# A masked three-attention transformer block: a new order of the stages, and masked scores in 32x32 tiles

## The chip, the cores and the metric

One core of a Trainium2 chip runs one program. The metric is the device time of one execution in microseconds: lower is better. The kernel before was timed three times: 1247.29 us median, 1241.07 to 1249.92 us.

## The reference

For 128 sequences of 64 tokens of width 128, 16 heads of width 8:

```
x = x + mha(x, x, mask0)            # f = 0: keys beyond a length are masked
x = x + mha(x, ctx, mask1)          # f = 1
x = x + relu(x @ W1 + b1) @ W2 + b2
# f = 2: attention on ctx with distance decay, causal
s  = q k^T / sqrt(8);  p = softmax(s, causal)
d  = sqrt((sum(p) - cumsum(p)) * |i - j|)
s  = s * clip(exp(-softplus(gamma) * d), 1e-5, 1e5)
x  = layernorm(x + softmax(s, causal) v Wo)
out = layernorm(x + relu(x @ W1' + b1') @ W2' + b2')
```

All of it is float32. The masks are 64x64 per sequence, one byte an element.

## The kernel before

The tokens are cut into 16 **groups** of 512 (8 sequences). Everything a group needs is cut into some 190 **stages** with names such as `S.0.2` (scores of attention 0, part 2 of 4): `Q`, `K`, `V` project, `KM` spreads the keys by head on GpSimd, `MASK` turns mask bytes into a bf16 bias on ScalarE, `S` makes scores on TensorE, `MAX` and `SUB` on VectorE take the row maximum away, `T` transposes on TensorE, `PX` is the exponential on ScalarE while it leaves PSUM, `PV` multiplies by the values on TensorE, `N` normalises on VectorE, `OT` and `OP` finish the attention; `H` and `Y` are the feed-forward; `X1`, `LN`, `NX`, `X2T`, `X3` the layer norms. The decay attention (f = 2) has a longer chain: `COPY`, `MAX.2`, `SUB.2` (GpSimd), `E1`, `D2` (a scan on VectorE), `PM` (GpSimd), `LG`, `D3`, `MAX2`, `SUB2` (GpSimd), then `T`. `get.X` empties the bank of stage X from PSUM, on ScalarE or VectorE.

The order of all this is written out by hand as three lists. `FILL` starts the first groups; `STEADY` is one **turn** and is repeated for the turns of `TURNS`; `DRAIN` ends the last groups. A stage has an **age** from `AGE_WORDS`: in turn t it works on group t - age, so that a turn touches nine ages. Only the order within one engine counts: every engine walks `PROGRAM`, takes the stages that are its own in that order, and waits at each for the semaphores of what it reads or overwrites. TensorE, VectorE, ScalarE, GpSimd and SP's DMA queue are five such in-order queues. A turn has 65 stages on TensorE, 53 on VectorE, 50 on ScalarE, 16 on GpSimd and 5 DMAs; it begins on TensorE with `PV.2.2`.

Buffers that set waits: the score banks `s_ps` are single, so that an `S` waits for the `SUB` (f < 2) or `COPY` (f = 2) of the `S` before it; `t_ps` has two halves; two banks `m_ps` are used in turn by all other TensorE stages, so that each of them waits for the emptying of the last but one; `ss` and `pt` have three buffers.

An `S` stage of f < 2 (line 487 on) writes a 128x1024 block: 128 rows are two sequences of 64 queries, the columns four rows of four heads with 64 keys. The mask goes in first, as bf16 matmuls of a 0/1 matrix `spread` with the bias: bias rows are packed 32 to a row group, so one round (`h = 0`, line 492) places queries 0 to 31 and a second round (`h = 1`) accumulates queries 32 to 63, eight 32x64 tiles each. Then eight float32 matmuls in 32x64 tiles add the scores (line 512). An `S` stage of f = 2 works in 32x32 tiles: 16 bf16 matmuls for the causal mask in one round (line 500) and 16 float32 matmuls (line 520), on 256 columns each where `p` is odd and on 128 where it is even. In the trace a float32 matmul leaves two records.

Of the kernel before, what the change touches and what calls it, by code (L numbers as in the profile page):

```python
# [5 lines left out]
NB, SEQ, D, H, DK, DFF = 128, 64, 128, 16, 8, 512  # L6
# [3 lines left out]
ROWS = 4  # L10
QH = H // ROWS
# [6 lines left out]
for _n, _w in (("q0", D), ("k0", D), ("v0", D), ("o0", D), ("q1", D), ("k1", D), ("v1", D), ("o1", D),  # L18
# [7 lines left out]
LOW = SEQ // 2  # L26
WIDTH = (LOW, SEQ)
C_IDENT, C_HEAD, C_SPREAD, C_CAUSAL, C_DIST, C_CARRY = 0, 128, 132, 260, 356, 452
# [18 lines left out]
FILL = (  # L47
# [151 lines left out]
    "OUT",  # L199
    "STORE",  # L200
)
TURNS = range(8, 16)


def parse(word):
# [35 lines left out]
def build(nc, x, ctx_in, mask0, mask1, weights, vecs, rows, gam, consts, out):  # L241
# [3 lines left out]
    with ExitStack() as ctx:  # L245
        def sb(name, shape, dt=F32):
            return ctx.enter_context(nc.sbuf_tensor(name, [P] + shape, dt))
# [8 lines left out]
        V = sb("V", [len(VECS)])  # L256
# [481 lines left out]
        def _(dve):  # L738
            v = nc.vector
# [290 lines left out]
```

## Time and profile before

| | before |
|---|---|
| median of three runs | 1247.29 us |
| profiled execution | 1250.48 us, span 1248.7 us |
| mean granted TensorE clock | 0.941 |
| TensorE busy | 1035.8 us (83%), 23584 matmul and 23584 weight-load records |
| VectorE busy | 845.1 us (68%) |
| ScalarE busy | 775.9 us (62%) |
| GpSimd busy | 608.6 us (49%) |

The span is from the first to the last instruction. A busy share is an average over a filling, a steady and a draining stretch, which have different limits; on an in-order engine the idle time before an instruction belongs to what that instruction waited for. Matmuls overlap at their ends, so a stage's cost to TensorE is read from its start to the start of the next stage.

### The profile page before, as it was taken

The page shows a single profiled execution, that of the slowest core. Times are in us where ns is not written, and L with a number is a line of the kernel's source. Part 1 is how long each engine was busy: PE and PEld are TensorE (multiplying, and loading weights), DVE is VectorE, ACT ScalarE, POOL GpSimd, SP SyncE. Part 2 cuts the span into 40 slices and gives each one's busy share as a digit, 9 for nine tenths or more (in the row PEclk, how much of TensorE's full clock was granted, in tenths as well). Part 3 has the DMA queues.
Part 4 walks back from the last instruction along what each step waited for, and adds up shares of the span by engine and source line. Part 5 has one row for each costly group of instructions (what it writes and reads, how often), then busy time and mean ns, then how long its engine had stood idle before and what let it go on. Part 6 is the DMA issues. An engine that isn't in the chain of part 4 may idle for free. (4 is left out here: it accounts for less than half of the span.)

```text
span 1248.7 us, 53555 instructions
## 1 busy us (share of the span) xinstructions
PE 1035.8 (83%) x23584; PEld 623.3 (50%) x23584; DVE 845.1 (68%) x1436; ACT 775.9 (62%) x1219; POOL 608.6 (49%) x504
## 2 busy tenths in 40 slices
PE   5796778879898988989898898988889898877664
PEld 3453545545554555555554555555555555544332
DVE  3454767767876868777676777777777777776552
ACT  3345565856757667666666667675767667664651
POOL 4025352653646454545555454454735556454750
PEclk9897999999999989989899999999999999999777
DMA  4100000000000001000000000000010000000000
GB/s 146 35 13 7 3 24 11 15 25 2 16 24 15 25 3 37 2 15 24 15 24 15 24 2 29 11 16 24 24 29 3 20 15 4 2 12 3 10 5 14
DMA packets 18899, 23.15 MB, mean 19 GB/s; under 512 B 1648, under 2 KB 14320, under 8 KB 18544
## 3 DMA queue, kind: packets, MB, share of 16 engines
q1 hardware_dynamic: 18672, 19.74, 5.2%
q8 instruction: 190, 3.11, 1.0%
q14 instruction: 37, 0.30, 0.1%
HBM read 15.54 MB, written 4.19 MB: 16 GB/s over the span
## 5 line engine op out<-in xcount | busy, mean ns | idle before, releaser
L728 ACT ACTIVATE pt<-t_ps 128x512 f32<-128x512 f32 x352 | 193.5, 594 | 100.0 <-PE t_ps L535 98.8
L951 POOL TENSOR_SCALAR km<-kx,const 128x512 f32<-128x512 f32 x192 | 130.6, 699 | 206.9 <-PE s_ps L520 112.4
L535 PE MATMUL t_ps<-const,ss 128*128 128x128 f32 x1408 | 203.8, 288 | 26.9 <-issue 13.0
L771 DVE TENSOR_REDUCE mx<-s_ps 128x16 f32<-128x1024 f32 x128 | 155.9, 1218 | 97.3 <-PE s_ps L512 95.3
L535 PEld LDWEIGHTS t_ps<-const,ss 128*128 128x128 f32 x1408 | 163.9, 147 | 90.0 <-issue 87.2
L914 POOL TENSOR_TENSOR ex<-sm,mxa 128x512 f32<-128x512 f32 x64 | 96.0, 1500 | 208.5 <-DVE mxa L796 208.0
L930 POOL TENSOR_TENSOR ex<-ex,distg 128x512 f32<-128x512 f32 x64 | 111.5, 1743 | 127.4 <-DVE rtot L806 127.3
L558 PEld LDWEIGHTS m_ps<-vb,pt 128*32 128x32 f32 x10240 | 112.3, 113 | 119.3 <-issue 118.8
L558 PE MATMUL m_ps<-vb,pt 128*32 128x18 f32 x10240 | 127.9, 189 | 49.1 <-issue 27.2
L779 DVE TENSOR_TENSOR ss<-s_ps,mx 128x1024 f32<-128x1024 f32 x128 | 155.6, 1215 | 8.3
L940 POOL TENSOR_TENSOR ss<-te,mxb 128x512 f32<-128x512 f32 x64 | 116.6, 1822 | 59.7 <-DVE mxb L817 47.8
L690 ACT ACTIVATE hT<-m_ps,V 128x512 f32<-128x512 f32 x128 | 87.6, 687 | 75.5 <-PE m_ps L605 74.7
L827 DVE RECIPROCAL rz<-m_ps 128x16 f32<-128x16 f32 x192 | 47.7, 249 | 114.7 <-PE m_ps L558 105.7
L803 DVE TENSOR_TENSOR_SCAN ex<-const,ex 128x528 f32<-128x528 f32 x64 | 121.6, 1900 | 4.4 <-ACT ex L708 4.4
L612 PE MATMUL m_ps<-hT,W 128*128 128x512 f32 x256 | 116.7, 598 | 0.3 <-ACT hT L690 0.3
L932 POOL TENSOR_TENSOR ex<-ex,rtot 128x512 f32<-128x512 f32 x64 | 107.8, 1685 | 5.0
L660 ACT ACTIVATE vb<-m_ps 64x512 f32<-64x512 f32 x96 | 60.5, 630 | 71.4 <-PE m_ps L456 70.6
L512 PE MATMUL s_ps<-km,qT 32*64 32x256 f32 x2048 | 89.6, 392 | 7.7 <-issue 6.7
L812 DVE SCALAR_TENSOR_TENSOR te<-te,sm 128x512 f32<-128x512 f32 x64 | 64.5, 1010 | 37.6 <-ACT te L718 37.4
L492 PE MATMUL s_ps<-mask_bias,spread 32*64 32x256 bf16 x2048 | 57.6, 286 | 33.2 <-DVE ss L779 22.4
L605 PE MATMUL m_ps<-x2T,W 128*128 128x512 f32 x128 | 76.8, 691 | 3.5 <-issue 1.9
L708 ACT ACTIVATE ex<-ex 128x512 f32<-128x512 f32 x64 | 53.6, 839 | 41.3 <-POOL ex L914 41.0
(86 smaller groups left out, 1620.5 us busy)
## 6 DMA issues: line engine op xcount, KB each, us to landing
cT<-ctx_in SPq DMA_DIRECT2D x16, 256.0 KB, 2.9
xA<-x SPq DMA_DIRECT2D x16, 256.0 KB, 2.9
mask_in<-mask SPq DMA_DIRECT2D x32, 128.0 KB, 2.7
out<-yo SPq DMA_DIRECT2D x16, 256.0 KB, 3.0
W<-weights SPq DMA_DIRECT2D x1, 1536.0 KB, 8.8
const<-consts SPq DMA_DIRECT2D x1, 832.0 KB, 10.0
W<-weights SPq DMA_DIRECT2D x1, 192.0 KB, 2.5
const<-consts SPq DMA_DIRECT2D x1, 178.0 KB, 3.8
```

Source lines behind the costliest of these rows:

```text
L535: last = tr(t_ps[:, q, j * P:(j + 1) * P], ss[t % SS][:, c:c + P], ident)
L558: last = mm(o[:, m * VW:(m + 1) * VW], weights_t, vb[f][:, n, m, :], start=True, stop=True)
L612: last = mm(bank[:, :], w(f"w2_{l}")[:, c * P:(c + 1) * P], hT[l][:, c, :], start=c == 0, stop=c == CHUNKS - 1)
L728: A(pt[t % PT][:, 4 * q:4 * q + 4, :], t_ps[:, q, :].rearrange("p (m t) -> p m t", m=4), ACT.Exp).then_inc(probs_ready, 2 if short else 1)
L771: v.tensor_reduce(out=mx[:, f, :].rearrange("p (r j) -> p r j", r=ROWS), in_=heads(s_ps[:, :, 0:QH * SEQ]), op=ALU.max, axis=AX.X).then_in ...
L779: v.tensor_tensor(ss[t % SS][:, :].rearrange("p (r j k) -> p r j k", r=ROWS, k=SEQ), heads(s_ps[:, :, 0:QH * SEQ]), mx[:, f, :].rearrange( ...
L803: v.tensor_tensor_scan(e, carry[u % 2][:, flat], e, 0.0, ALU.mult, ALU.add).then_inc(scan_done, 1)
L914: g_.tensor_tensor(ex[k][u // 2 % ES][:, :, 0:WIDTH[k]], by_head(sm[k], k), mxa[:, k, :, None].broadcast_to([P, H, WIDTH[k]]), ALU.subtrac ...
L930: g_.tensor_tensor(e, e, distg[k][:, :, :], ALU.mult).then_inc(dist_done, 1)
L932: g_.tensor_tensor(e, e, rtot[:, k, :, None].broadcast_to([P, H, WIDTH[k]]), ALU.mult).then_inc(scaled_done, 1)
L940: g_.tensor_tensor(by_head(ss[t % SS], k), by_head(te[k], k), mxb[:, k, :, None].broadcast_to([P, H, WIDTH[k]]), ALU.subtract).then_inc(su ...
L951: last = g_.tensor_scalar(km[f][:, j, :], kx[f][:, :], head_rows[:, j:j + 1], 1.0, ALU.mult, ALU.mult)
```

## The change

All masked scores go in 32x32 tiles: an `S` stage of f < 2 places its mask with 16 bf16 matmuls in one round (no second, accumulating round) and adds the scores with 16 float32 matmuls in place of 8, as f = 2 does. The `spread` matrix shrinks from 2x64 to 32 columns, and the table of constants with it. `STEADY`, `FILL`, `DRAIN` and the ages are new: a turn touches eight ages, `STEADY` runs for turns 7 to 15 (before: 8 to 15), and its first stage on TensorE is `T.2.1`. The number of stages of each engine is the same, and so is every other instruction.

```diff
-C_IDENT, C_HEAD, C_SPREAD, C_CAUSAL, C_DIST, C_CARRY = 0, 128, 132, 260, 356, 452
+C_IDENT, C_HEAD, C_SPREAD, C_CAUSAL, C_DIST, C_CARRY = 0, 128, 132, 164, 260, 356
...
 STEADY = (
-    "MASK.1 get.Q.1 PV.2.2 Q.1 D2.2.1 LG.2.0 PV.2.3 S.1.0 OT.2 get.OT.2 N.2.2 V.2 S.1.1 N.2.3 OP.2 MAX.1.0 K.0 "
-    "SUB.1.0 MAX.1.1 X1 get.V.2 LG.2.1 T.1.0 S.2.2 T.1.1 get.OP.2 D3.2.0 SUB.1.1 LN.0.0 D3.2.1 PX.1.0 S.2.3 PV.1.0 "
-    "COPY.2.2 LN.0.1 get.K.0 COPY.2.3 PX.1.1 NX.0 N.1.0 S.1.2 X2T LOADM.1 PM.2.1 K.2 get.X2T get.K.2 MAX2.2.0 "
-    "MAX.1.2 MASK.0 SUB.1.2 MAX.2.2 PV.1.1 get.H.1.0 H.1.0 N.1.1 S.1.3 T.1.2 VL PV.1.2 PX.1.2 T.2.0 S.0.0 H.1.1 "
-    "T.1.3 MAX.1.3 get.VL E1.2.2 PX.2.0 SUB.1.3 LOADM.0 H.1.2 KM.2 SUB2.2.0 get.H.1.1 PX.1.3 STORE PV.1.3 SUB.2.2 "
-    "MAX2.2.1 N.1.2 MAX.0.0 PV.2.0 KM.1 OT.1 SUB.0.0 get.H.1.2 N.1.3 get.OT.1 N.2.0 D2.2.2 S.0.1 get.H.1.3 H.1.3 OUT "
-    "OP.1 Y.1 SUB.2.3 E1.2.3 V.1 MAX.0.1 get.OP.1 X3 T.0.0 get.V.1 MAX.2.3 PX.0.0 LN.1.1 LOADC PX.0.1 PM.2.2 S.0.2 "
-    "T.0.1 get.Y.1 PX.2.1 PV.0.0 T.2.1 SUB.0.1 H.0.0 H.0.1 LOADX LN.1.0 H.0.2 MAX.0.2 NX.1 N.0.0 get.H.0.0 SUB2.2.1 "
-    "PM.2.3 get.H.0.1 H.0.3 get.H.0.2 KM.0 get.H.0.3 SUB2.2.2 D2.2.3 T.0.2 SUB.0.2 D3.2.2 Y.0 MAX2.2.2 S.0.3 Q.0 "
-    "LG.2.2 Q.2 PV.0.1 S.2.0 T.0.3 get.Y.0 PX.0.2 SUB.2.0 LG.2.3 S.2.1 get.Q.0 MAX.0.3 PV.0.2 get.Q.2 PV.0.3 V.0 "
-    "SUB.0.3 K.1 D3.2.3 OT.0 COPY.2.0 PX.0.3 SUB.2.1 N.0.1 MAX.2.0 N.0.2 COPY.2.1 E1.2.0 PV.2.1 SUB2.2.3 get.V.0 "
-    "get.K.1 OP.0 T.2.2 get.OT.0 T.2.3 PM.2.0 MAX.2.1 N.0.3 MAX2.2.3 D2.2.0 E1.2.1 PX.2.2 PX.2.3 N.2.1 get.OP.0")
+    "T.2.1 S.1.0 D2.2.0 V.1 MAX.1.0 K.0 get.Q.0 V.0 T.2.3 SUB.1.0 D2.2.1 N.2.1 N.2.2 S.1.1 PX.2.1 MAX.1.1 get.V.1 "
+    "N.2.3 PV.2.1 E1.2.1 PM.2.0 PV.2.2 PM.2.1 T.1.0 PV.2.3 get.K.0 V.2 SUB.1.1 PV.1.0 get.V.0 PX.2.3 S.1.2 N.1.0 "
+    "LG.2.0 D3.2.0 PX.1.0 get.V.2 MAX.1.2 LG.2.1 OT.2 T.1.1 SUB2.2.0 K.1 SUB.1.2 S.2.2 get.OT.2 OP.2 VL MAX2.2.0 "
+    "LOADX get.K.1 PX.1.1 D3.2.1 COPY.2.2 get.VL OUT X1 T.2.0 get.OP.2 S.2.3 PX.2.0 LN.0.1 COPY.2.3 LN.0.0 T.1.2 "
+    "PV.2.0 S.1.3 get.X2T get.K.2 X2T K.2 MAX.2.2 NX.0 E1.2.2 H.1.0 get.H.1.0 PX.1.2 PV.1.1 get.H.1.1 N.2.0 LOADM.0 "
+    "PX.1.3 S.0.0 H.1.1 T.1.3 E1.2.3 MASK.1 MAX.1.3 SUB.1.3 PV.1.2 MAX.2.3 get.H.1.2 PV.1.3 STORE get.OT.1 LOADC "
+    "get.H.1.3 KM.2 PX.0.0 N.1.1 MAX.0.0 get.H.0.0 S.0.1 SUB.0.0 PX.0.1 N.1.2 LG.2.2 H.1.2 T.0.0 OT.1 get.H.0.1 "
+    "get.H.0.2 N.1.3 D2.2.2 MAX.0.1 SUB.2.2 SUB.0.1 H.1.3 get.H.0.3 get.OP.1 MAX.0.2 N.0.0 SUB.0.2 MASK.0 SUB.2.3 "
+    "PX.0.2 D2.2.3 OP.1 S.0.2 PM.2.2 LN.1.1 PV.0.0 H.0.0 LG.2.3 D3.2.2 PX.0.3 T.0.1 MAX.0.3 H.0.1 S.0.3 get.Y.1 Y.1 "
+    "MAX2.2.1 SUB.0.3 LN.1.0 MAX2.2.2 H.0.2 H.0.3 X3 KM.1 T.0.2 PM.2.3 get.Q.2 NX.1 COPY.2.0 SUB2.2.1 get.Y.0 Y.0 "
+    "T.0.3 KM.0 PV.0.1 PV.0.2 LOADM.1 Q.2 PV.0.3 N.0.1 S.2.0 N.0.2 OT.0 S.2.1 SUB2.2.2 D3.2.3 N.0.3 MAX.2.0 MAX2.2.3 "
+    "SUB.2.0 OP.0 get.OT.0 COPY.2.1 T.2.2 Q.0 SUB2.2.3 E1.2.0 get.OP.0 MAX.2.1 Q.1 SUB.2.1 PX.2.2 get.Q.1")
 FILL = (
 ...
-TURNS = range(8, 16)
+TURNS = range(7, 16)
...
-        spread = sb("spread", [2, SEQ], BF16)
+        spread = sb("spread", [LOW], BF16)
...
                     if f < 2:
-                        for h in range(2):
-                            for r in range(ROWS):
-                                row = slice(32 * r, 32 * r + 32)
-                                for s in range(2):
-                                    mm(s_ps[64 * s:64 * s + 64, r, 0:QH * SEQ]
-                                       .rearrange("p (j k) -> p j k", k=SEQ), spread[row, h, :],
+                        for r in range(ROWS):
+                            row = slice(32 * r, 32 * r + 32)
+                            for s in range(2):
+                                for h in range(2):
+                                    at = 64 * s + LOW * h
+                                    mm(s_ps[at:at + LOW, r, 0:QH * SEQ]
+                                       .rearrange("p (j k) -> p j k", k=SEQ), spread[row, :],
                                        bias[f][row, h, 2 * p + s, None, :].broadcast_to([32, QH, SEQ]),
-                                       start=h == 0, stop=False)
+                                       start=True, stop=False)
...
-                            for s in range(2):
-                                t0 = (2 * p + s) * SEQ
-                                last = mm(s_ps[64 * s:64 * s + 64, r, 0:QH * SEQ]
+                            for b in range(4):
+                                t0 = (2 * p + b // 2) * SEQ
+                                last = mm(s_ps[32 * b:32 * b + 32, r, 0:QH * SEQ]
                                           .rearrange("p (j k) -> p j k", k=SEQ),
-                                          qT[f][32 * r:32 * r + 32, t0:t0 + SEQ],
+                                          qT[f][32 * r:32 * r + 32, t0 + LOW * (b % 2):t0 + LOW * (b % 2) + LOW],
                                           km[f][32 * r:32 * r + 32, :, t0:t0 + SEQ], start=False, stop=True)
```

## Rows read from the trace of the kernel before

**Rows 1.** Busy times by stretch: the fill, twelve full turns, the drain, one turn.

```profile
core 0: us, PE busy (x) PEld busy (x) DVE busy (x) ACT busy (x) POOL busy (x), PEclk, DMA share, GB/s
0.00:249.20 249.20, 193.75 (x4415) 117.49 (x4416) 141.63 (x217) 133.23 (x207) 98.11 (x108) 0.92 0.10 32
249.20:1109.00 859.80, 752.12 (x17610) 454.61 (x17610) 630.85 (x1068) 575.79 (x906) 442.84 (x355) 0.97 0.06 16
1109.00:1248.70 139.70, 89.90 (x1560) 51.19 (x1560) 72.64 (x153) 66.86 (x107) 67.64 (x43) 0.81 0.03 9
470.30:541.30 71.00, 63.73 (x1481) 38.77 (x1483) 52.34 (x90) 48.47 (x77) 36.61 (x30) 0.95 0.07 18
```

**Rows 2.** Timeline of TensorE in that turn: start, length, instruction, records, idle before and releaser.

```profile
476.41 0.42 PE L492 MATMUL s_ps<-mask_bias,spread 32*64 32x256 bf16 x16 [1.08 <-DVE ss L779]
...
484.72 0.61 PE L558 MATMUL m_ps<-vb,pt 128*32 128x18 f32 x45 [0.53 <-issue]
...
527.65 0.71 PE L520 MATMUL s_ps<-km,qT 32*32 32x256 f32 x27 [0.47 <-issue]
...
531.54 0.62 PE L558 MATMUL m_ps<-vb,pt 128*32 128x18 f32 x29 [2.16 <-issue]
...
540.25 1.06 PE L535 MATMUL t_ps<-const,ss 128*128 128x128 f32 x8 [0.81 <-issue]
```

**Rows 3.** Busy times, columns as in rows 1, between two successive mid-stage stops of TensorE.

```profile
456.54:460.48 3.94, 1.88 (x127) 1.31 (x126) 1.68 (x3) 1.54 (x2) 0.39 (x1) 0.83 0.02 4
527.65:531.54 3.89, 1.73 (x126) 1.22 (x127) 1.68 (x3) 1.54 (x2) 1.11 (x2) 0.90 0.02 4
600.09:603.71 3.62, 1.79 (x126) 1.27 (x126) 1.67 (x3) 1.54 (x2) 0.39 (x1) 0.83 0.02 5
```

**Rows 4.** DMA queues of the page: packets, MB, share of 16 engines' span.

```profile
q8 instruction: 190, 3.11, 1.0%
```

**Rows 5.** Timeline of TensorE: one score stage of f < 2, and the stage after it.

```profile
644.21 0.42 PE L492 MATMUL s_ps<-mask_bias,spread 32*64 32x256 bf16 x16
644.45 0.61 PE L512 MATMUL s_ps<-km,qT 32*64 32x256 f32 x16
645.00 1.12 PE L605 MATMUL m_ps<-x2T,W 128*128 128x512 f32 x2
```

**Rows 6.** The same view: one score stage of f = 2 with odd p, and the next.

```profile
814.58 0.33 PE L500 MATMUL s_ps<-causal,spread 32*32 32x256 bf16 x16
814.70 0.91 PE L520 MATMUL s_ps<-km,qT 32*32 32x256 f32 x32
815.54 0.43 PE L558 MATMUL m_ps<-vb,pt 128*32 128x18 f32 x26
```

**Rows 7.** Groups of instructions by line and shape, whole run: count, busy, mean ns, idle before.

```profile
L771 DVE TENSOR_REDUCE mx<-s_ps 128x16 f32<-128x1024 f32 x128 | 155.9, 1218 | 97.3 <-PE s_ps L512 95.3
L779 DVE TENSOR_TENSOR ss<-s_ps,mx 128x1024 f32<-128x1024 f32 x128 | 155.6, 1215 | 8.3
L951 POOL TENSOR_SCALAR km<-kx,const 128x512 f32<-128x512 f32 x192 | 130.6, 699 | 206.9 <-PE s_ps L520 112.4 <-PE s_ps L512 86.0 <-ACT kx L651 8.1
L512 PE MATMUL s_ps<-km,qT 32*64 32x256 f32 x2048 | 89.6, 392 | 7.7 <-issue 6.7 <-ACT qT L649 1.1
L660 ACT ACTIVATE vb<-m_ps 64x512 f32<-64x512 f32 x96 | 60.5, 630 | 71.4 <-PE m_ps L456 70.6
L520 PE MATMUL s_ps<-km,qT 32*32 32x256 f32 x1024 | 33.3, 399 | 3.3 <-issue 3.3
L702 ACT ACTIVATE sm<-s_ps 128x1024 f32<-128x1024 f32 x32 | 32.7, 1022 | 17.3 <-PE s_ps L520 17.3
L865 DVE BATCH_NORM_STATS2 st<-m_ps 128x6 f32<-128x128 f32 x128 | 28.3, 284 | 12.0 <-PE m_ps L584 6.1 <-PE m_ps L591 5.9
L812 DVE SCALAR_TENSOR_TENSOR te<-te,sm 128x512 f32<-128x512 f32 x32 | 23.8, 743 | 34.8 <-ACT te L718 34.6
L869 DVE BATCH_NORM_AGGREGATE mv<-st 128x2 f32<-128x6 f32 x128 | 11.6, 153 | 0.0
```

More of the change, by code:

```diff
@@ L34 @@
 STEADY = (
[12 rows of a table removed]
-FILL = (
[59 rows of a table removed]
-DRAIN = (
[74 rows of a table removed]
-AGE_WORDS = (
-    "LOADX",
[15 rows of a table removed]
[12 rows of a table added]
+FILL = (
[58 rows of a table added]
+DRAIN = (
[58 rows of a table added]
+AGE_WORDS = (
[15 rows of a table added]
     "OUT",
@@ L500, in _ @@
                                 mm(s_ps[32 * b:32 * b + 32, r, 0:QH * WIDTH[k]]
-                                   .rearrange("p (j k) -> p j k", k=WIDTH[k]), spread[row, 0, 0:32],
+                                   .rearrange("p (j k) -> p j k", k=WIDTH[k]), spread[row, :],
                                    causal16[row, None, both[k]].broadcast_to([32, QH, WIDTH[k]]),
@@ L746, in _ @@
             dve.wait_ge(const_loaded, 16)
-            v.tensor_copy(spread[:, :, :].rearrange("p a b -> p (a b)"),
-                          const[:, C_SPREAD:C_SPREAD + 2 * SEQ]).then_inc(setup_dve, 1)
+            v.tensor_copy(spread[:, :], const[:, C_SPREAD:C_SPREAD + LOW]).then_inc(setup_dve, 1)
             v.tensor_copy(causal16[:, :], const[:, C_CAUSAL:C_CAUSAL + LOW + SEQ]).then_inc(setup_dve, 1)
@@ L1005 @@
     low = part % LOW
-    for h in range(2):
-        consts[part, C_SPREAD + SEQ * h + LOW * h + low] = 1.0
+    consts[part, C_SPREAD + low] = 1.0
     ahead = np.concatenate([low[:, None] - np.arange(LOW), LOW + low[:, None] - np.arange(SEQ)], axis=1)
```

279 rows, old and new, of tables (AGE_WORDS, DRAIN, FILL) are left out of this document.

## The prediction, on record before the result was known

> **What bounds the kernel now.** I read the busy times by stretch first. Over the twelve full turns TensorE is busy 752.12 of 859.8 us, VectorE 631, ScalarE 576 and GpSimd 443 [rows 1]. A full turn lasts 71.65 us; 62.7 of it are TensorE's work, 9.0 it idles, and no other engine comes near: TensorE's work and its stops make the time. Its 65 stages take 62.7 / 65 = 0.96 us each, which I use below as the cover that one stage gives. Fill and drain are looser, 193.75 of 249.2 us and 89.90 of 139.7.
>
> Next I read TensorE's timeline in one turn, which idles 71.00 - 63.73 = 7.27 us [rows 1]. The reader should see two kinds of stop. Some stand at the head of a stage and are waits for another engine: 1.08 us at S.1.1 (behind SUB.1.0) and 0.81 us at T.2.3 (behind PX.2.2) [rows 2]. The others break a stage after 19 of 64 matmuls, 5 of 32, or 99 of the 128 of PV.0.2 and PV.0.3, where the code waits for nothing: 0.53 + 0.47 + 2.16 = 3.16 us, named "issue". So I counted what runs between two such stops: 127 + 126, 126 + 127 and 126 + 126 matmul and weight-load records [rows 3], three times the same. And the DMA queue for instructions moved 3.11 MB in 190 packets [rows 4]; TensorE's 47168 records are 248 for each packet. I take it that TensorE's program comes in blocks of about 253 records, and that a block takes 3.62 to 3.94 us to be there, even where its records are busy for only 1.73 to 1.88 us [rows 3]. Stages dense in records (a PV has 128, an S of f < 2 has 64) run into it. The granted clock in these stretches is 0.83 to 0.90, against 0.97 over the full turns: part of them runs at the lower of the two levels, 1.2 and not 2.4 GHz.
>
> **Part 1: the tiles.** The trace holds the new form already: an S stage of f = 2 with odd p has 16 bf16 and 16 float32 matmuls in 32x32 tiles on 256 columns, which every S of f < 2 becomes. From its start to the next stage's it takes 815.54 - 814.58 = 0.96 us [rows 6]; the old form takes 645.00 - 644.21 = 0.79 [rows 5]. The mask part does get shorter, 0.12 us for 0.24. But 32 float32 records then run for 0.91 us where 16 ran for 0.61, and in the groups 33.3 / 32 = 1.04 us a stage stand against 89.6 / 128 = 0.70 [rows 7]. So a stage gets 0.17 us longer. Eight a turn are +1.36 us on the engine that is the bound. Ends: 0.34 - 0.12 = +0.22 us a stage, and -0.11 if what draws out the 32 records does not act here.
>
> By the Trainium skill's page "TensorE: Matmul & The Clock Gate", section "Measured speedup vs the span model", the tiles of a pack overlap but for about 4 ns each. By that rule 16 tiles would cost about what 8 do and the stage would lose its mask round; 0.91 against 0.61 us speaks against it for float32.
>
> **Part 2: the records.** An S of f < 2 goes from 32 matmuls and 32 loads to 48 and 48, so a turn gets 8 x 32 = 256 more, one block more where it had 11.5. What that costs depends on where dense stages meet. A run of stages has their number times 0.96 us, and wants 3.8 us for each 253 records. Old: S.2.0, T.0.3, S.2.1, PV.0.2, PV.0.3 and V.0 hold 528 records in 5.8 us and want 7.9. New: S.1.1, PV.2.1, PV.2.2, T.1.0, PV.2.3, V.2, PV.1.0 and S.1.2 hold 720 in 7.7 and want 10.8; PV.0.1, PV.0.2, Q.2, PV.0.3, S.2.0, OT.0 and S.2.1 hold 588 in 6.7 and want 8.8. Low end: one block more at the mean loss, 3.16 / 11.5 = +0.3 us a turn. High end: the stops grow as what is missing does. Two smaller old runs (S.2.2 to S.1.2 with 400 records, VL to S.0.0 with 328) make it 2.1 + 1.2 + 1.1 = 4.4 us, one more new one (PV.1.2 to S.0.1, 352) 3.1 + 2.1 + 2.4 = 7.6, and 3.16 x 7.6 / 4.4 = 5.5, so +2.3. I take +1.0, below the middle, since a wait for an engine and a stop for a block can share their time.
>
> By the Trainium skill's page "Runtime: NRT & Kernel Launch", section "Instruction fetch mechanics", programs are fetched in blocks of 256 instructions and the fetch is hidden behind issue. The count agrees with rows 3; the hiding doesn't, by the 2.16 us of rows 2. By that rule this term is 0.
>
> **Part 3: the order.** Every stage is moved, so I read the new turn queue by queue.
> - S.1.1 gets V.1, K.0, V.0 and T.2.3 ahead of it (3.8 us) and had OT.2 and V.2 (1.9), against MAX.1.0 and SUB.1.0, 1.22 + 1.22 us: the 1.08 goes. T.2.3 gets seven stages behind T.2.2 and had none: the 0.81 goes.
> - V.0 has K.0 alone (0.96) behind V.1, and needs the bank that get.V.1 empties in 2 x 0.63 us and a handover: +0.4. S.2.2 has OT.2, T.1.1 and K.1 (2.9) against D3.2.0, MAX.1.2 and SUB.1.2, 0.74 + 2.43: +0.3. S.1.3 needs COPY.2.3 (1.02), on ScalarE behind LN.0.1, which waits for LN.0.0 (4 x 0.28 + 4 x 0.15) after X1; four stages (3.8) against some 4.2 with the small steps: +0.4 [rows 7].
> - GpSimd: KM.2 (4 x 0.70 us) goes ahead of SUB.2.2 and waits for S.2.3; behind it queue SUB.2.2, then E1.2.2, get.H.1.0 and PX.1.2 on ScalarE. Between S.2.3 and H.1.0 lie six stages, 5.8 us, so this is covered; without the cover H.1.0 would wait.
> - ScalarE: LG.2.1 stands ahead of get.OT.2, and so of OP.2, and waits for PM.2.1 on GpSimd: covered by some 1 us.
> - SP: the five loads and stores of a turn are issued at least half a turn ahead of their readers, at a DMA share of 0.06: nothing; a late load would show at Q.0, K.1 or MASK. The smaller spread and constants are set-up, under the first mask's load.
>
> That is -1.9 and +1.1, of which half should fall into the block stops of the same stages (all three lie beside the run of 720): -1.4 a turn. Ends: -1.9 and a further -1.5 if the 2.2 us that I have not named shrink too; and +1.0, since my reading has every other engine on time.
>
> **The sum.** +1.36 + 1.0 - 1.4 = +0.96 us a turn, times 12 is +11.5. Outside lie 32 of the 128 stages, 5.4 us, half under waits: +2.7. For the rest of fill and drain 0 (the first S of groups 3 to 15 keep their places in TensorE's queue), with 12 us either way. Together +14 on a profiled execution of 1250.48 us (span 1248.7); the median is 3.2 us below it, and 1247.29 + 14 = **1261 us**.
>
> **The rivals.**
> - The order wins: the named waits go, the new ones hide, the unnamed ones shrink, the added block costs its low end. 1.36 + 0.3 - 1.9 - 1.5 = -1.7 a turn, -21 + 3: **1229 us**. It decides from a gain at waits of 1.7 us a turn on. For it: S.1.1 and T.2.3 recur and clearly get cover; against: three new short ones. Chance 0.28.
> - Tiles and blocks in full: 8 x 0.22 + 2.3 - 0.7 = +3.4 a turn, +40 + 5: **1292 us**. The run of 720 records speaks for it; that the waits can share the stops, against. Chance 0.12.
> - The added block is hidden, 12 us less than my forecast: **1249 us**. It is what "Runtime: NRT & Kernel Launch" would have. Chance 0.12.
> - The tiles do what they are meant to, 0.11 us shorter a stage and not 0.17 longer: 128 x 0.28 = 36 us less, **1225 us**. Rows 6 speak against it; it is the span model of "TensorE: Matmul & The Clock Gate". Chance 0.05.
> - My forecast, 1261 give or take 12: 0.43.
>
> **How the numbers follow.** A measurement of this kernel tells about 1% from no change: faster is below 1235, slower above 1260. Faster: 0.28 + 0.05 less 0.02 for the first one's upper end, 0.31. Same: 0.12 and 0.18 of the forecast, 0.30. Slower: 0.25 of the forecast, 0.12 and 0.02, 0.39. The range 1218 to 1284 leaves out some 0.1 on either side; the likeliest case alone gives 1249 to 1273.
>
> **What would show it.** In the trace after: an S of f < 2 takes 0.96 us to the next stage; stops inside a stage stand about 253 records apart, some 4 us a turn of them, in the two runs named; no idle microsecond at S.1.1 and T.2.3; instruction packets go up by 16, to 206. I am wrong in the tiles if an S stays at 0.79 us; wrong in the records if the stops inside stages don't grow; wrong in the order if TensorE idles 2 us a turn less, or more, than the 9.0 + 1.0 - 1.4 = 8.6 of the sum.

## The result: 1200 us, faster by 3.7%, and outside the range

| | before | after |
|---|---|---|
| median | 1246.13 us (four runs, 1241.07 to 1249.92) | 1200.01 us (four runs, 1191.11 to 1206.67) |
| ratio | 1 | 0.963, interval 0.955 to 0.971 |
| profiled execution | 1250.48 us, span 1248.7 us | 1191.11 us, span 1189.3 us |
| mean granted TensorE clock | 0.941 | 0.958 |

The forecast was 1261 us in a range of 1218 to 1284; the rival in which the order wins stood at 1229. The time came out below both. The profiled execution of after is the shortest of its four, 8.9 us below their median, so what its trace saves is a little more than what the median saves.

From the page of the changed kernel: the busy time of each engine, the granted clock of TensorE in 40 slices, and the DMA queue for instructions (packets, MB, share).

```profile
PE 1019.8 (86%) x25632; PEld 623.7 (52%) x25632; DVE 847.3 (71%) x1436; ACT 769.1 (65%) x1219; POOL 601.4 (51%) x504
...
PEclk8998999999999999999999999999989999989876
...
q8 instruction: 206, 3.38, 1.1%
```

TensorE has 2048 matmul records more than before (23584) and yet is busy 16 us less (1035.8 before). The packets are 206, as counted in advance. VectorE, ScalarE and GpSimd are busy for what they were, within 8 us.

Busy times of the changed kernel by stretch, with the columns of [rows 1]: fill, twelve full turns, drain.

```profile
0.00:220.80 220.80, 180.63 (x4687) 108.75 (x4688) 140.02 (x213) 126.33 (x197) 93.02 (x105) 0.95 0.11 36
220.80:1049.20 828.40, 745.71 (x19221) 459.86 (x19219) 631.17 (x1070) 572.64 (x910) 440.48 (x356) 0.98 0.06 17
1049.20:1189.30 140.10, 93.47 (x1726) 55.06 (x1726) 76.12 (x156) 70.09 (x112) 67.89 (x43) 0.81 0.03 9
```

Against [rows 1] the fill is 28.4 us shorter, the twelve turns 31.4 us, the drain the same. Almost half of the gain is in a stretch that the prediction set to 0. In the turns TensorE idles 828.4 - 745.7 = 82.7 us where it idled 107.7, and it is busy 6.4 us less although it got 8 x 12 longer score stages.

TensorE's timeline in one turn of the changed kernel (start, length, instruction, records, idle before and releaser).

```profile
557.40 0.70 PE L424 MATMUL m_ps<-xL,W 128*128 128x512 f32 x1 [0.72 <-issue]
...
561.00 0.31 PE L483 MATMUL s_ps<-causal,spread 32*32 32x256 bf16 x9 [0.25 <-issue]
...
565.99 0.33 PE L475 MATMUL s_ps<-mask_bias,spread 32*32 32x256 bf16 x16
566.12 0.90 PE L495 MATMUL s_ps<-km,qT 32*32 32x256 f32 x32
566.95 1.15 PE L438 MATMUL m_ps<-W,cT 128*64 128x64 f32 x32
...
569.63 1.15 PE L438 MATMUL m_ps<-W,xA 128*64 128x64 f32 x32 [0.47 <-ACT vb L643]
570.71 1.09 PE L518 MATMUL t_ps<-const,ss 128*128 128x128 f32 x8
571.74 0.33 PE L475 MATMUL s_ps<-mask_bias,spread 32*32 32x256 bf16 x16
...
575.96 0.38 PE L541 MATMUL m_ps<-vb,pt 128*32 128x18 f32 x24 [0.68 <-issue]
576.27 1.15 PE L438 MATMUL m_ps<-W,cT 128*64 128x64 f32 x32
577.35 0.74 PE L541 MATMUL m_ps<-vb,pt 128*32 128x18 f32 x64
578.27 0.29 PE L475 MATMUL s_ps<-mask_bias,spread 32*32 32x256 bf16 x6 [0.17 <-DVE ss L761]
579.84 0.31 PE L475 MATMUL s_ps<-mask_bias,spread 32*32 32x256 bf16 x10 [1.28 <-issue]
```

What the prediction said of single stages is all here. S.1.0 takes 566.95 - 565.99 = 0.96 us to the next stage, the figure of [rows 6]. V.0 waits 0.47 us for the emptying of V.1 (forecast 0.4). T.2.3 (570.71) and S.1.1 (571.74) follow without a gap, where [rows 2] had 0.81 and 1.08 us. The stops inside stages lie in the two runs named: 0.72 and 0.25 us in the run from PV.0.1 to S.2.1, 0.68 and 1.28 us in the run of 720 records; between the last two run 24 + 32 + 64 + 6 = 126 matmul records, as in [rows 3]. So the reading of the parts was good, and the total was not.

### The profile page after: what moved, and what is told of

Read it like the earlier page. It is cut to its first block and busy times, and to the rows that moved or that the text cites. A ratio compares the mean times of both kernels' runs of the same rounds, so it can differ in the third digit from the quotient of the medians.

```text
span 1189.3 us, 57651 instructions
## 1 busy us (share of the span) xinstructions
PE 1019.8 (86%) x25632; PEld 623.7 (52%) x25632; DVE 847.3 (71%) x1436; ACT 769.1 (65%) x1219; POOL 601.4 (51%) x504
## 5 line engine op out<-in xcount | busy, mean ns | idle before, releaser
L518 PE MATMUL t_ps<-const,ss 128*128 128x128 f32 x1408 | 196.3, 282 | 17.6 <-ACT pt L711 6.2
L896 POOL TENSOR_TENSOR ex<-sm,mxa 128x512 f32<-128x512 f32 x64 | 107.0, 1671 | 134.0 <-DVE mxa L778 134.0
L922 POOL TENSOR_TENSOR ss<-te,mxb 128x512 f32<-128x512 f32 x64 | 104.7, 1637 | 125.3 <-DVE mxb L799 99.0
L541 PEld LDWEIGHTS m_ps<-vb,pt 128*32 128x32 f32 x10240 | 109.8, 112 | 80.1 <-issue 77.8
L541 PE MATMUL m_ps<-vb,pt 128*32 128x18 f32 x10240 | 126.3, 188 | 29.1 <-issue 23.6
L495 PE MATMUL s_ps<-km,qT 32*32 32x256 f32 x4096 | 123.7, 389 | 11.8 <-issue 11.0
L785 DVE TENSOR_TENSOR_SCAN ex<-const,ex 128x528 f32<-128x528 f32 x64 | 116.5, 1821 | 18.3 <-ACT ex L691 18.1
L914 POOL TENSOR_TENSOR ex<-ex,rtot 128x512 f32<-128x512 f32 x64 | 99.7, 1557 | 5.0
L588 PE MATMUL m_ps<-x2T,W 128*128 128x512 f32 x128 | 76.9, 692 | 5.3 <-ACT x2T L667 2.5
L643 ACT ACTIVATE vb<-m_ps 64x512 f32<-64x512 f32 x96 | 60.6, 632 | 31.3 <-PE m_ps L438 30.3
L595 PEld LDWEIGHTS m_ps<-hT,W 128*128 128x128 f32 x256 | 46.1, 190 | 54.8 <-issue 51.5
L685 ACT ACTIVATE sm<-s_ps 128x512 f32<-128x512 f32 x64 | 51.9, 811 | 34.6 <-PE s_ps L503 34.5
L778 DVE TENSOR_REDUCE mxa<-sm 128x16 f32<-128x512 f32 x64 | 60.1, 939 | 19.5 <-ACT sm L685 19.5
```

The source lines that it names most:

```text
L495: last = mm(s_ps[32 * b:32 * b + 32, r, 0:QH * SEQ] .rearrange("p (j k) -> p j k", k=SEQ), qT[f][32 * r:32 * r + 32, t0 + LOW * (b % 2):t0 ...
L518: last = tr(t_ps[:, q, j * P:(j + 1) * P], ss[t % SS][:, c:c + P], ident)
L541: last = mm(o[:, m * VW:(m + 1) * VW], weights_t, vb[f][:, n, m, :], start=True, stop=True)
L595: last = mm(bank[:, :], w(f"w2_{l}")[:, c * P:(c + 1) * P], hT[l][:, c, :], start=c == 0, stop=c == CHUNKS - 1)
L785: v.tensor_tensor_scan(e, carry[u % 2][:, flat], e, 0.0, ALU.mult, ALU.add).then_inc(scan_done, 1)
L896: g_.tensor_tensor(ex[k][u // 2 % ES][:, :, 0:WIDTH[k]], by_head(sm[k], k), mxa[:, k, :, None].broadcast_to([P, H, WIDTH[k]]), ALU.subtrac ...
```

## The experiments

The first four test which half of the change does what; two ask where the gain of the order comes from; the rest test waits, records and the clock. Each is compared with the kernel before on the same chip, whose median there was 1249.65 us (experiments 1 to 4), 1251.66 (5 to 8) and 1249.01 (9 and 10). The changed kernel stood beside a median of 1246.13, so a difference between its 1200.01 us and an experiment can be off by the 3 to 6 us between these medians: by the ratios the experiments stand 2 to 5 us lower against it.

**1. The order alone.** The kernel before, with the new lists, ages and turns; its score stages stay in 32x64 tiles.

```diff
 STEADY = (
-    "MASK.1 get.Q.1 PV.2.2 Q.1 D2.2.1 LG.2.0 PV.2.3 S.1.0 OT.2 get.OT.2 N.2.2 V.2 S.1.1 N.2.3 OP.2 MAX.1.0 K.0 "
+    "T.2.1 S.1.0 D2.2.0 V.1 MAX.1.0 K.0 get.Q.0 V.0 T.2.3 SUB.1.0 D2.2.1 N.2.1 N.2.2 S.1.1 PX.2.1 MAX.1.1 get.V.1 "
...
-TURNS = range(8, 16)
+TURNS = range(7, 16)
```

> The new order of the stages with the old tiles (masks of f < 2 in two rounds of 32x64 tiles). Theory A, the order carries the gain and the tiles cost: 128 score stages go back from 0.96 to 0.79 us, 22 us less than the changed kernel, and its added block a turn goes, some 6 us: about 1172 us, ratio 0.94. Theory B, the tiles carry the gain: the time returns to 1230 us or more, ratio 0.99 or above.

Measured: 1168.68 us, ratio 0.935 (0.930 to 0.940): 81 us faster than before, and 31 us faster than the whole change. Its stretches:

```profile
0.00:222.90 222.90, 176.14 (x4238) 106.69 (x4239) 139.74 (x213) 126.23 (x197) 92.75 (x105) 0.95 0.11 36
222.90:1028.10 805.20, 728.27 (x17686) 450.28 (x17684) 627.37 (x1070) 571.58 (x911) 439.36 (x357) 0.98 0.06 17
1028.10:1170.70 142.60, 93.70 (x1662) 54.28 (x1662) 75.84 (x156) 69.80 (x112) 67.53 (x43) 0.80 0.03 9
```

The instructions are those of before. Of the 78 us between the two spans, 26.3 are the fill and 54.6 the twelve turns; the drain gives 2.9 back. In the turns TensorE idles 30.7 us less and is also busy 23.9 us less, with the same matmuls.

**2. The tiles alone.** The changed kernel with the old lists.

```diff
-TURNS = range(7, 16)
+TURNS = range(8, 16)
```

> The old order with the new 32x32 tiles. Theory A: 22 us for the score stages and some 6 for added instruction blocks, so about 1274 us, ratio 1.02. Theory B, the tiles carry the gain: about 1210 us, ratio 0.97. Theory C, TensorE's waits hide it: ratio within 1% of 1.

Measured: 1285.01 us, ratio 1.028 (1.023 to 1.033). Its stretches:

```profile
0.00:253.50 253.50, 201.46 (x4824) 121.58 (x4825) 139.48 (x216) 132.08 (x206) 98.80 (x108) 0.88 0.10 31
253.50:1144.40 890.90, 774.22 (x19188) 467.06 (x19188) 632.72 (x1068) 577.77 (x907) 437.09 (x354) 0.96 0.06 16
1144.40:1285.70 141.30, 92.49 (x1625) 52.56 (x1624) 72.72 (x153) 66.52 (x107) 65.05 (x43) 0.79 0.03 9
```

The tiles cost 35.4 us by the medians; under the new order they cost 1200.01 - 1168.68 = 31.3 us. The prediction's terms for tiles, added block and the stages outside the full turns sum to (1.36 + 1.0) x 12 + 2.7 = 31.0. That half of the sum is right.

**3. One round for the masks, old tiles for the scores.** The changed kernel, with its float32 scores as eight 32x64 tiles again.

```diff
-                            for b in range(4):
-                                t0 = (2 * p + b // 2) * SEQ
-                                last = mm(s_ps[32 * b:32 * b + 32, r, 0:QH * SEQ]
+                            for s in range(2):
+                                t0 = (2 * p + s) * SEQ
+                                last = mm(s_ps[64 * s:64 * s + 64, r, 0:QH * SEQ]
```

> The changed kernel with the masks in one round of 32x32 tiles and the scores back in eight 32x64 tiles. Theory A, 16 float32 tiles are what lengthens the stage: a score stage of f < 2 takes some 0.68 us (0.79 less one mask round of 0.11), 0.28 less than the changed kernel's, and half its added records go: about 1160 us, ratio 0.93. Theory B, a change of tile shape inside the stage empties the array: 0.8 us or more a stage, about 1175 us, ratio 0.943. Theory C, records and not tiles lengthen it: 0.85 us.

Measured: 1178.06 us, ratio 0.943 (0.938 to 0.947). TensorE's timeline of one such stage and the next:

```profile
633.59 0.33 PE L475 MATMUL s_ps<-mask_bias,spread 32*32 32x256 bf16 x16
633.85 0.69 PE L495 MATMUL s_ps<-km,qT 32*64 32x256 f32 x16
634.47 0.74 PE L541 MATMUL m_ps<-vb,pt 128*32 128x18 f32 x64
```

The stage takes 634.47 - 633.59 = 0.88 us, less than the 0.96 of the change and more than the old 0.79 [rows 5, 6]. The mask is down in 0.33 us, but where the tile shape changes the scores begin 0.26 us behind its start (0.24 behind two rounds, 0.12 where both have the new shape), and they run for 0.69 us where they ran for 0.61. So the single round earns nothing as long as the scores keep their shape: 128 stages x 0.09 = 11.5 us longer than experiment 1 by this row, and 1178.06 - 1168.68 = 9.4 by the medians (1174.59 to 1179.94 us against 1166.04 to 1172.46). The float32 tiles and their records make the other 22 us of the 31.

**4. Fewer records.** The changed kernel with the PV stages of f < 2 as 16 matmuls of 64 columns of weights in place of 32 of 32, which takes 512 records, loads included, out of a turn.

```diff
+                            if f < 2:
+                                for s in range(2):
+                                    last = mm(bank[64 * s:64 * s + 64, m * VW:(m + 1) * VW],
+                                               pt[t % PT][:, m, 64 * s:64 * s + 64], vb[f][:, 2 * p + s, m, :],
+                                               start=True, stop=True)
+                                continue
```

> The changed kernel with each PV stage of f < 2 as 16 matmuls of 64 columns in place of 32 of 32 columns: 512 matmul and weight-load records fewer a turn of 3200, two instruction blocks. Theory A, stops inside a stage are TensorE waiting for its next block of instructions: they fall from some 63 us to under 35, and the time by 20 to 35 us, to about 1172 us, ratio 0.94. Theory B, these stops have another cause: they stay, the time stays within 1% of 1200 us, or grows where 64 columns overlap less.

Measured: 1177.65 us, ratio 0.942 (0.938 to 0.947), 22 us less than the changed kernel. The PV group of the changed kernel, with the scores beside it, and the same groups here (busy, mean ns, idle before and its releasers):

```profile
L541 PE MATMUL m_ps<-vb,pt 128*32 128x18 f32 x10240 | 126.3, 188 | 29.1 <-issue 23.6 <-ACT pt L711 2.9 <-DVE on L811 1.4
L495 PE MATMUL s_ps<-km,qT 32*32 32x256 f32 x4096 | 123.7, 389 | 11.8 <-issue 11.0 <-ACT qT L632 0.6
```

```profile
L535 PE MATMUL m_ps<-vb,pt 128*64 128x18 f32 x4096 | 140.8, 213 | 4.8 <-issue 3.7 <-ACT pt L717 0.5 <-ACT vb L649 0.3
L495 PE MATMUL s_ps<-km,qT 32*32 32x256 f32 x4096 | 120.9, 390 | 3.1 <-issue 2.6 <-ACT qT L638 0.5
...
L547 PE MATMUL m_ps<-vb,pt 128*32 128x18 f32 x2048 | 26.3, 189 | 8.9 <-issue 5.0 <-ACT pt L717 2.6 <-DVE on L817 0.9
```

The 10240 records of PV are 4096 and 2048 here. Its matmuls are busy longer (140.8 + 26.3 against 126.3 us), but the "issue" time ahead of them goes from 23.6 to 3.7 + 5.0 us, and ahead of the scores, which the edit doesn't touch, from 11.0 to 2.6. The stops belong to the stream of instructions and not to a stage. The full turns of this kernel, columns as in [rows 1]:

```profile
227.50:1035.60 808.10, 756.02 (x16150) 485.51 (x16148) 644.48 (x1070) 571.78 (x911) 438.34 (x357) 1.00 0.06 17
```

The granted clock is 1.00 to two digits, where the changed kernel has 0.98: with the stops, most of the time at the lower level went too.

**5 and 6. The turn's list alone.** All turns, the first and last too, walk `STEADY`; `FILL` and `DRAIN` are not used. Once in the changed kernel (5), once in the kernel before (6).

```diff
-PROGRAM = placed(FILL) + [(stage, turn - AGES[stage]) for turn in TURNS
-                          for stage in map(parse, STEADY.split())] + placed(DRAIN)
+PROGRAM = [(stage, turn - AGES[stage]) for turn in range(GROUPS + 9) for stage in map(parse, STEADY.split())
+           if 0 <= turn - AGES[stage] < GROUPS]
```

> The changed kernel without the hand-written lists for filling and draining: the list of a full turn is run for all turns, and stages of groups that do not exist are left out. The fill of the changed kernel was 28 us shorter than before (249.2 to 220.8 us). Theory A, that gain lies in the list of a turn, which the fill only follows: the time stays within 1.5% of 1200 us. Theory B, it lies in the special list: the time grows by 25 us or more, to 1225 us or above, ratio 0.98.

> The kernel before with its list of a full turn run for all turns, in place of its lists for filling and draining. Theory A, the old turn's waits are also the fill's: within 1.5% of 1246 us, ratio 0.985 to 1.015. Theory B, the old fill list was itself the bad part: the time falls by 20 us or more, ratio below 0.985.

Measured: 1208.40 us, ratio 0.966 (0.960 to 0.971), and 1248.66 us, ratio 0.997 (0.993 to 1.000). Each is within 1% of its own kernel with the lists, so most of the gain is not in how `FILL` was written out. It is not all of it: by the starts of TensorE's stages the new order is 243.8 - 229.3 = 14.5 us ahead of the old at the 180th stage, where it is 23 ahead with the lists. The changed kernel reaches that stage 9.5 us later without its list than with it (219.8 us), in one trace each.

**7. S.1.1 further ahead.** In the changed kernel S.1.1 goes right behind K.0, ahead of V.0 and T.2.3, about where it stood.

```diff
-    "T.2.1 S.1.0 D2.2.0 V.1 MAX.1.0 K.0 get.Q.0 V.0 T.2.3 SUB.1.0 D2.2.1 N.2.1 N.2.2 S.1.1 PX.2.1 MAX.1.1 get.V.1 "
+    "T.2.1 S.1.0 D2.2.0 V.1 MAX.1.0 K.0 S.1.1 get.Q.0 V.0 T.2.3 SUB.1.0 D2.2.1 N.2.1 N.2.2 PX.2.1 MAX.1.1 get.V.1 "
```

> The changed kernel with one stage moved in the list of a turn: S.1.1 stands behind S.1.0, V.1 and K.0, with two stages of cover as before the change, in place of four. Theory A, a wait at one place costs what its missing cover is: TensorE idles about 0.9 us at S.1.1 in each of nine turns, less the 0.47 us that V.0 then no longer waits: +4 to +8 us, about 1206 us. Theory B, what is lost there is given back by later waits: within 2 us of the changed kernel, and the idle time only changes its place.

Measured: 1207.95 us, ratio 0.968 (0.962 to 0.973). The interval overlaps that of the changed kernel, so the wait of S.1.1 by itself is worth less than this measurement can tell: 0.5% by the ratios, if anything. In its trace S.1.1 waits 6.1 us in the twelve full turns, where the changed kernel has 0.6, and V.0 nothing, where it has 4.3: the wait has mostly changed its place.

**8. The new order, the old tiles, the fewer records.** Experiment 1 with the edit of experiment 4.

> New order, old tiles, and each PV of f < 2 as 16 matmuls of 64 columns: the two changes that helped alone. If they add, 1169 us less the 22 us that fewer records gave the changed kernel: about 1147 us, ratio 0.918. If the block stops of the order-only kernel (64.9 us) overlap with its other waits: about 1158 us, ratio 0.927.

Measured: 1158.73 us, ratio 0.927 (0.923 to 0.931), the shortest of all: 41 us less than the changed kernel. Its full turns:

```profile
219.90:1012.90 793.00, 739.57 (x14613) 474.96 (x14612) 645.35 (x1070) 572.46 (x911) 439.05 (x357) 1.00 0.06 17
```

The fewer records save 10 us here and 22 in experiment 4. In both, the wide PV makes TensorE 10 to 11 us busier in the full turns (756.0 - 745.7, 739.6 - 728.3) and its idle time falls to 52 or 53 us (808.1 - 756.0, 793.0 - 739.6): from 82.7 in the changed kernel, but from 76.9 in experiment 1. The two gains overlap, they don't add.

**9. Work that nobody needs.** The kernel before with three more transposes on TensorE ahead of T.2.3, into the half of `t_ps` that T.2.3 then overwrites: it adds 48 transposes, 273 ns each at the median, where TensorE had waited.

```diff
+                    if (f, p) == (2, 3) and t and TAILS.order[t - 1] == (("T", 2, 2), g):
+                        wait(pe, probs_ready, 2 * t - 2)
+                        pe.nop(nofuse=True)
+                        for j in range(3):
+                            tr(t_ps[:, 1, j * P:(j + 1) * P], ss[t % SS][:, (4 + j) * P:(5 + j) * P], ident)
```

> The kernel before with three transposes of no use added in front of T.2.3, into the half of its PSUM tile that T.2.3 overwrites next: work for TensorE in the 0.81 us that it waits there in each turn. Nothing is moved. Theory A, the lower clock is granted after stretches in which TensorE does little, and half the order's gain in the full turns is that less work runs at it: time at the lower level in the full turns (54.6 us of 861) falls by 15 us or more, and the kernel gets faster by 5 to 12 us although it does more, ratio 0.99 to 0.996. Theory B, this wait has no part in it: the same within 3 us, or slower by what does not fit in the wait.

Measured: 1243.95 us, ratio 0.995 (0.992 to 0.998). It does more and takes 0.5% less, though the interval reaches to 0.2%. Span and mean granted clock of the profiled executions, before and here:

```profile
core 0: 1248.7 us, clock 0.941
```

```profile
core 0: 1241.4 us, clock 0.958
```

Over all executions the mean clock is 0.944 for the kernel before (23 of them) and 0.953 here (12). The full turns of this trace, columns as in [rows 1]:

```profile
245.00:1104.00 859.00, 747.38 (x17684) 452.75 (x17683) 632.73 (x1071) 575.64 (x906) 441.30 (x357) 0.98 0.06 16
```

In them TensorE is busy 4.7 us less, with the useless transposes counted, but idles 859.0 - 747.4 = 111.6 us in place of 107.7. Between the starts of the same stages the twelve turns take 859.2 us and those of before 861.3, so they hold some 2 of the 7.3 us by which this execution is shorter; 4.4 are there at the 180th stage, in the fill.

**10. One wait alone, in the old order.** The kernel before with S.1.1 behind K.0, so that SUB.1.0 has time.

```diff
-    "MASK.1 get.Q.1 PV.2.2 Q.1 D2.2.1 LG.2.0 PV.2.3 S.1.0 OT.2 get.OT.2 N.2.2 V.2 S.1.1 N.2.3 OP.2 MAX.1.0 K.0 "
-    "SUB.1.0 MAX.1.1 X1 get.V.2 LG.2.1 T.1.0 S.2.2 T.1.1 get.OP.2 D3.2.0 SUB.1.1 LN.0.0 D3.2.1 PX.1.0 S.2.3 PV.1.0 "
+    "MASK.1 get.Q.1 PV.2.2 Q.1 D2.2.1 LG.2.0 PV.2.3 S.1.0 OT.2 get.OT.2 N.2.2 V.2 N.2.3 OP.2 MAX.1.0 K.0 "
+    "SUB.1.0 S.1.1 MAX.1.1 X1 get.V.2 LG.2.1 T.1.0 S.2.2 T.1.1 get.OP.2 D3.2.0 SUB.1.1 LN.0.0 D3.2.1 PX.1.0 S.2.3 PV.1.0 "
```

> The kernel before with one stage moved: S.1.1 stands behind OT.2, V.2, OP.2 and K.0 (four stages of cover) and no longer behind OT.2 and V.2. Theory A, the wait of 0.85 us a turn at S.1.1 goes, and that alone: 7 to 10 us faster, ratio 0.992 to 0.994. Theory B, MAX.1.1 and SUB.1.1 come later by the same and S.2.2 waits in its place: within 3 us of before.

Measured: 1258.88 us, ratio 1.005 (1.003 to 1.008): slower by 0.5%. TensorE's waits over the whole run (us in total, times, longest), before and here, and one of the new waits in the timeline:

```profile
PE s_ps L492 <- DVE ss L779: 22.4, 20, 2.8
...
PE m_ps L584 <- DVE xT L854: 2.1, 9, 0.3
```

```profile
PE m_ps L584 <- DVE xT L854: 18.0, 9, 2.2
PE s_ps L492 <- DVE ss L779: 14.9, 13, 2.8
...
480.14 0.63 PE L584 MATMUL m_ps<-const,xT 128*128 128x128 f32 x4 [2.16 <-DVE xT L854]
```

The wait for SUB got 7.5 us shorter. But S.1.1 now ends later, MAX.1.1 on VectorE with it, and get.OP.2 queues behind MAX.1.1; X1 on TensorE needs get.OP.2 and now waits 2 us in nine turns, where that wait was 2.1 us over the whole old run. The repair of one wait in this order made another that is larger.

## Why the prediction was wrong

**Right: the tiles and the records.** The stage takes 0.96 us; the added block and the tiles together cost 31 to 35 us where the sum had 31.0 (experiments 1 and 2). By the stretches it is (890.9 - 859.8) / 12 = 2.6 us a turn in the old order and (828.4 - 805.2) / 12 = 1.9 in the new (in the profiled run that was 8.9 us below its median), against 2.36 forecast. TensorE's idle time inside stages, mostly block stops, goes over the twelve full turns from 41.9 us in before to 51.8 in after: 0.8 us a turn where the sum had 1.0. That it hangs on the number of records is shown by experiment 4: half of the records out of one kind of stage takes it from 51.8 to 17.7 us, in stages that were not edited too. The Trainium skill's page "Runtime: NRT & Kernel Launch", section "Instruction fetch mechanics", has the fetch of the next block mostly hidden; stops of 0.68 and 1.28 us, 126 matmul records apart in dense stages, and the 22 us of experiment 4 say that here it is not, and the measurement decides. The rivals that rest on hidden blocks or on cheaper tiles are both out: experiment 3 finds a loss even where the mask round alone is taken. The span model of the Trainium skill's page "TensorE: Matmul & The Clock Gate" (section "Measured speedup vs the span model") would have 16 overlapping tiles cost about what 8 do; 0.90 us against 0.61 again says no for float32.

**Wrong: Part 3, the order, and the line on fill and drain.** The step that failed is "-1.4 a turn" with "for the rest of fill and drain 0, with 12 us either way". It made -16.8 us; the order alone is -81 by the medians and -78.0 between the profiled spans. Where the 78 lie, from [rows 1] and the stretches of experiment 1:

| term of the order | predicted | measured |
|---|---|---|
| TensorE's idle time in twelve turns | -16.8 | 76.9 - 107.7 = -30.7 |
| TensorE's own work in them | 0 | 728.3 - 752.1 = -23.9 |
| fill | 0 | 222.9 - 249.2 = -26.3 |
| drain | 0 | 142.6 - 139.7 = +2.9 |
| sum | -16.8 | -78.0 |

*Idle time.* Sorted by stage over the twelve turns, idle time at the heads of stages falls from 65.7 us in before to 32.0 in experiment 1, and inside stages it goes from 41.9 to 44.7. The two waits named went (S.1.1 from 9.6 to 0.7 us, T.2.3 from 7.0 to 0), though they were worth 16.6 us and not the 1.89 x 12 = 22.7 that one turn suggested. Of the three new ones, V.0 (+3.5 us) and S.2.2 (+3.0) came at about the size read, and S.1.3 got +1.3 where 4.8 was forecast. That nets -8.1 of the -33.7 at the heads. What was taken wrongly is the part not named, the 2.2 us a turn that the forecast let stand: it carries the other 25.6 us. The largest piece of it is PV.2.3, which waited 6.9 us in the old turns for VectorE to empty its bank and does not wait in the new ones; this line of before, over the whole run, has that wait (us, times, longest):

```profile
PE m_ps L558 <- DVE on L829: 7.7, 9, 2.1
```

With the -1.5 that the prediction kept for its low end, the term would have been -1.4 - 1.5 = -2.9 us a turn; measured is -30.7 / 12 = -2.6.

*TensorE's own work.* The prediction saw the granted clock at 0.83 to 0.90 in [rows 3] and priced it at nothing. In the old order one such stretch begins in the longest block stop of [rows 2], the 2.16 us that end at 531.54. Two windows of before, up to it and from it, columns as in [rows 1]:

```profile
524.00:530.80 6.80, 4.83 (x267) 3.47 (x267) 4.61 (x8) 3.78 (x6) 3.84 (x4) 1.00 0.02 5
530.80:537.60 6.80, 5.98 (x112) 4.27 (x116) 3.10 (x6) 2.52 (x4) 5.44 (x3) 0.50 0.01 2
```

At 0.50, the lower of the two levels, 1.2 GHz, TensorE did V.0 and K.1 among others; K.1 took 2.08 us here and takes 1.02 under the new order at full clock (582.12 us in the trace of after). Each of the twelve stretches at the lower level in the old turns begins in or behind a stop of TensorE; the longest stop near its start was 0.8 to 2.5 us. The whole group of K.1 and its like (64 matmuls, busy, mean ns) shows it:

```profile
L442 PE MATMUL m_ps<-cT,W 128*128 128x512 f32 x64 | 41.5, 736 | 3.1 <-DMA W<-weights 1.1 <-ACT kx L651 1.0 <-DVE on L829 0.9
```

```profile
L424 PE MATMUL m_ps<-cT,W 128*128 128x512 f32 x64 | 35.0, 631 | 0.2 <-DVE on L811 0.2
```

The first line is of before, the second of experiment 1. 736 ns is a mix of instructions at 592 and at 1222; under the new order fewer are of the second kind. Summed over the clock's record, TensorE spends 54.6 us of the twelve old turns at the lower level and 27.3 in experiment 1 (27.3 in after). K.1 takes twice as long there, so half of the time at the lower level is lost by it: at most 27.3 / 2 = 13.7 of the 23.9 us. The other 10 I have not separated: which stage's records overlap which changed at every place, and there are fewer separate stops (178 in place of 226) that end such an overlap. For the clock speak the executions of one and the same kernel: of the 23 of before beside experiment 9, the five with the lowest mean clock (0.935 to 0.939) took 1249.0 to 1256.7 us and the five with the highest (0.948 to 0.952) 1244.4 to 1248.1. This is a correlation: what lowers the clock in an execution may cost time of its own. Experiment 9 fits it: useless work in place of a wait, less time at the lower level (30.7 us of the full turns in place of 54.6), a shorter run, though its full turns are only 2 us shorter. (With two levels, 2 x (1 - 0.941) x 1248.7 = 147 us of the old span are at the lower one, and 2 x (1 - 0.958) x 1241.4 = 104 there.) That in experiment 9 it is the clock and not the changed timing of the waits is likely, not shown; the waits could move as they did in experiment 10.

*The fill.* It was set to 0 because the first score stages keep their places. They do keep their places, but not their times. The fill has waits too, and work at the lower level. By the stretches its idle time falls from 249.20 - 193.75 = 55.45 us to 222.90 - 176.14 = 46.76, 8.7 less, and TensorE's work in it by 17.6. Of that, up to 10.3 can be the clock (41.0 us of the old fill are at the lower level, 20.5 of the new), and a part belongs to the turns behind, since the cut at the first full turn falls at slightly less work (4238 matmul records against 4415): at the same 180th stage experiment 1 is 21 us ahead and not 26. Experiments 5 and 6 say that most of it comes with the list of the turn, since 14.5 of the changed kernel's 23 us stay without `FILL`. How much is the smaller depth (eight ages in place of nine) and how much single waits is open. By equal counts of TensorE's stages, the changed kernel is 23 us ahead at the 180th, 39 at the 470th, 50 at the 795th and 59 at the last.

*The rival that was nearest.* "The order wins" had the right cause and the right sign, and 1229 because it too left fill and clock at 0. With them (-26 + 3 - 24) it would have stood at 1182, 18 below what was measured, since it took more at the waits than came (-3.4 us a turn against -2.6) and less for tiles and block (1.66 against 1.9 to 2.6). The test set in advance, 2 us of idle time a turn less than 8.6, came out at 82.7 / 12 = 6.9: 1.7 less, short of it, since the larger part of the miss was not idle time at all.

Taken apart, the change joins an order worth -81 us to tiles that cost +31. It does what it says (eight ages, one mask round), and the tiles are the part that a later version should drop, as experiments 1 and 8 do.

## What to carry to other kernels

Price a new order by three things: the waits that it moves, the clock that TensorE is granted behind its stops, and the fill, which walks the same list. Where an engine's program is dense, count its instructions by the block (here some 253 records) as one counts bytes: halving the records of one kind of stage helped its neighbours too. And test a change of two halves by halves, since here the half that cost was hidden in the gain of the other.

## What the hardware showed that was not expected

- Sixteen bf16 tiles in one round save 0.12 us against two rounds of eight, but only where the float32 tiles behind them have the same shape. Behind another shape the scores begin 0.26 us after the mask and not 0.12, and the same eight tiles run for 0.69 us and not 0.61 (experiment 3).
- Forty-eight transposes for nothing made a kernel that TensorE bounds 0.5% shorter, with the mean granted clock up from 0.941 to 0.958 in the profiled executions and from 0.944 to 0.953 over all (experiment 9).
- The same kernel's executions differ by the clock that they were granted: in the kernel before, five at 0.935 to 0.939 took 1249.0 us or more, five at 0.948 to 0.952 1248.1 or less.
